# A new order of turns, unnormalised memory exponentials and refilled seams in a two-layer decoder kernel

## The diff under test

It does four things. The urgency of a stage gets a term by layer (`PULL`), and the lead of the earlier streams goes from 2.0 to 2.47. In memory attention the exponentials are transposed and multiplied with the values before they are normalised; the reciprocals are widened by ScalarE (`rw`), turned to features-first by two matmuls with the identity (`spread`), and multiplied in by VectorE (`on`), while GpSimd's product is gone. The normalisations' epsilon addition goes from VectorE to GpSimd, and the ternary layer has one scalar operation less. At the end of part one the last turned weights use another bank, and the first stream's query projection is done there; early in part one the NF4 scale codes are worked out in two steps instead of one.

```diff
-HOP, LEAD = 0.15, 2.0
+HOP, LEAD = 0.15, 2.47
+PULL = {"lin": -1.9, "ffn": -2.0, "fat": 4.2, "mem": 6.8, "mem0": 0.6}
+EARLY_ONCE = ["lin_q"]
...
+            if i == ROUND_CODES:
+                round_codes()
...
         for q in range(2):
             pe.wait_ge(wt_ready, 3 + q)
+            if q == 1:
+                pe.wait_ge(early_xt, 2)
...
-                    last = nc.tensor.transpose(bank[q].bitcast(BF16)[0:rows, at:at + P], src, g.identb[:, :])
+                    last = nc.tensor.transpose(bank[TURN_W3[q]].bitcast(BF16)[0:rows, at:at + P], src, g.identb[:, :])
             last.then_inc(wt_full, 1)
+
+        pe.wait_ge(early_loaded, 16 * len(g.early_loads))
+        for m in range(KT):
+            for k in range(KT):
+                nc.tensor.matmul(bank[1][:, m * S:(m + 1) * S], g.wq0[:, k, m * P:(m + 1) * P], g.first_xt[0][:, k, :],
+                                 start=k == 0, stop=k == KT - 1)
...
-        return [f"{layer}_stats DVE .66 {after}", f"{layer}_aggr DVE .16", f"{layer}_eps DVE .08", f"{layer}_pow POOL .67",
+        return [f"{layer}_stats DVE .66 {after}", f"{layer}_aggr DVE .24", f"{layer}_eps POOL .2", f"{layer}_pow POOL .67",
...
-                                         "pn POOL 1.86", "pt PE 1.02", "pte ACT .92", "o PE .58", "ote ACT .36")]
+                                         f"pt PE 1.02 mem{t}_exp", "pte ACT .92", "o PE .58", "ote ACT .36",
+                                         f"rw ACT .45 mem{t}_rd", "spread PE .46", f"on DVE .33 mem{t}_ote mem{t}_spread")]
...
-                nc.gpsimd.tensor_tensor(by_head(s), by_head(s), den[s][:, t, :].unsqueeze(2).broadcast_to([P, XH, M]),
-                                        ALU.mult).then_inc(mem_pn[t], 1)
...
+                inverse = den[s][:, t, :].rearrange("p (r k c) -> p k r c", k=KT, c=4)
+                for k in range(KT):
+                    last = nc.scalar.activation(
+                        xt[s][:, t, k * P:(k + 1) * P].rearrange("p (r c e) -> p r c e", c=4, e=XD),
+                        inverse[:, k].unsqueeze(3).broadcast_to([P, 2, 4, XD]), ACT.Copy)
+                last.then_inc(mem_rwide[t], 1)
...
+            elif part == "on":
+                dve.wait_ge(mem_oraw[t], n[s])
+                dve.wait_ge(mem_spread[t], n[s])
+                cols = ot[s][:, :, t * P:(t + 1) * P]
+                nc.vector.tensor_tensor(cols, cols, PA[s][:, KT * P:2 * KT * P].rearrange("p (k n) -> p k n", k=KT),
+                                        ALU.mult).then_inc(mem_o[t], 1)
...
+            elif part == "spread":
+                pe.wait_ge(mem_rwide[t], n[s])
+                for k in range(KT):
+                    last = nc.tensor.matmul(PA[s][:, (KT + k) * P:(KT + k + 1) * P], xt[s][:, t, k * P:(k + 1) * P],
+                                            g.ident[:, :], start=True, stop=True)
+                last.then_inc(mem_spread[t], 1)
...
-    urgency = lambda b, i: rest[i] + (max(rest) if b < STREAMS else 0.0) + LEAD * (STREAMS - b % STREAMS)
+    pull = [PULL.get(name.partition("_")[0], 0.0) for name in names]
+    urgency = lambda b, i: rest[i] + pull[i] + (max(rest) if b < STREAMS else 0.0) + LEAD * (STREAMS - b % STREAMS)
```

More of the change, by code:

```diff
@@ L277, in attention_part @@
     FIRST_A, FIRST_B = 6, 2
+    TURN_W3 = (0, FIRST_A)
     NF_REP = 12
@@ L316, in later_head @@
         return c % NP == k and (not known(i) or i // NP >= 1) and runs(i, 0)
-    MASKS, CODES, SUM_ABS, TERNARY, HIDDEN, ROUNDING = 2, 3, (4, 5), 7, 8, (7, 8)
+    MASKS, CODES, ROUND_CODES, SUM_ABS, TERNARY, HIDDEN, ROUNDING = 2, 3, 4, (4, 5), 7, 8, (7, 8)
     LIN_MAX, KV_MAX, LIN_ALL, LIN_SCALE, KV_HI = 1, (6, 7), 9, 10, FIRST + ROUNDS * BODY
@@ L684, in _ @@
                 last = nc.scalar.activation(g.w3t[0:rows, k, :],
-                                            bank[q].bitcast(BF16)[0:rows, k % 3 * D:(k % 3 + 1) * D], ACT.Copy)
+                                            bank[TURN_W3[q]].bitcast(BF16)[0:rows, k % 3 * D:(k % 3 + 1) * D],
+                                            ACT.Copy)
             last.then_inc(wt_ready, 1)
@@ L831, in scale_codes, with round_codes @@
             chain(nc.vector.tensor_tensor(qs[:, :, :], cen[:, :, :], wide(qf), ALU.mult))
+        def round_codes():
+            wide = lambda t: t[:, :].unsqueeze(2).broadcast_to([RB, 3, SUPER])
             after_chain()
@@ L962, in preparation @@
                 nc.vector.reciprocal(trec[:, :], g.tscale[:, :]).then_inc(tern, 1)
-                nc.vector.tensor_scalar(g.tscale255[:, :], g.tscale[:, 1:2], 1.0 / 255.0, None, ALU.mult)
+                nc.vector.tensor_scalar(g.tscale_root[:, :], g.tscale[:, 0:1], float(255.0 ** -0.5), None, ALU.mult)
             if i == MASKS:
@@ L1325, in norm_sems @@
     def norm_sems(name):
-        return {k: sem(f"{name}_{k}") for k in ("veps", "rstd", "xn", "xt_full", "xt_ready", "added")}
+        return {k: sem(f"{name}_{k}") for k in ("mv", "veps", "rstd", "xn", "xt_full", "xt_ready", "added")}
     lin, ffn, fat, mem, ter = (norm_sems(k) for k in ("lin", "ffn", "fat", "mem", "ter"))
@@ L1348, in streams_part @@
     two = lambda k: [sem(f"mem_{k}{t}") for t in range(ST)]
-    mem_s_full, mem_max, mem_sub, mem_exp, mem_sum, mem_rden, mem_pn = (
-        two(k) for k in ("s_full", "max", "sub", "exp", "sum", "rden", "pn"))
-    mem_pt_full, mem_pt, mem_o_full, mem_o = (two(k) for k in ("pt_full", "pt", "o_full", "o"))
+    mem_s_full, mem_max, mem_sub, mem_exp, mem_sum, mem_rden, mem_spread = (
+        two(k) for k in ("s_full", "max", "sub", "exp", "sum", "rden", "spread"))
+    mem_pt_full, mem_pt, mem_o_full, mem_oraw, mem_o, mem_rwide = (
+        two(k) for k in ("pt_full", "pt", "o_full", "oraw", "o", "rwide"))
     mem_out, mem_go = (sem(f"mem_{k}") for k in ("out", "go"))
@@ L1358, in streams_part @@
     stored = sem("stored")
-    NORM = ["stats", "aggr", "eps", "sh", "xn", "lo"]
+    NORM = ["stats", "aggr", "sh", "xn", "lo"]
     ROWS_BY_SCALAR = ("mem", "ter")
@@ L1398, in streams_part @@
         work += [f"ter{t}_{w}" for w in ("h PE 1.74" + (" ter0_nte ter0_add" if t else ""), "max DVE 1.13", "m0 DVE .12",
-                                         f"relu ACT 1.0 ter{t}_max", f"c0 DVE .24 ter{t}_m0", "c1 DVE .08",
-                                         f"sq ACT 1.04 ter{t}_relu ter{t}_c1", "n DVE .6", "nt PE .45", "nte ACT .91",
+                                         f"relu ACT 1.0 ter{t}_max", f"c0 DVE .24 ter{t}_m0",
+                                         f"sq ACT 1.04 ter{t}_relu ter{t}_c0", "n DVE .6", "nt PE .45", "nte ACT .91",
                                          "out PE .9", "add DVE .4")]
@@ L1429, in stage @@
         def stage(s, name, layer, part):
-            if part == "pow":
+            if part == "eps":
+                ln = norms[layer]
+                pool.wait_ge(ln["mv"], nth_norm(layer, s))
+                inside, eps = (1.0 + 1e-6, LN_EPS * 1e-6) if layer == "mem" else (1.0, LN_EPS)
+                nc.gpsimd.tensor_scalar(rstd[s][:, :], mv[s][:, :, 1], inside, eps, ALU.mult, ALU.add).then_inc(ln["veps"], 1)
+            elif part == "pow":
                 ln = norms[layer]
@@ L1440, in stage @@
                                         ALU.subtract).then_inc(ffn_hl[s], 1)
-            elif part == "pn":
-                t = tile_of(layer)
-                pool.wait_ge(mem_rden[t], n[s])
-                nc.gpsimd.tensor_tensor(by_head(s), by_head(s), den[s][:, t, :].unsqueeze(2).broadcast_to([P, XH, M]),
-                                        ALU.mult).then_inc(mem_pn[t], 1)
             elif name == "lin_bias":
@@ L1478, in stage @@
             elif name == "lin_qt":
-                act.wait_ge(lin_q_full, n[s])
+                if s:
+                    act.wait_ge(lin_q_full, s)
                 for m in range(KT):
@@ L1533, in stage @@
                 nc.scalar.activation(ot[s][:, :, t * P:(t + 1) * P], PA[s][:, 0:KT * P].rearrange("p (k n) -> p k n", k=KT),
-                                     ACT.Copy, scale=g.anykey[:, s:s + 1]).then_inc(mem_o[t], 1)
+                                     ACT.Copy, scale=g.anykey[:, s:s + 1]).then_inc(mem_oraw[t], 1)
+            elif part == "rw":
+                t = tile_of(layer)
+                act.wait_ge(mem_rden[t], n[s])
+                inverse = den[s][:, t, :].rearrange("p (r k c) -> p k r c", k=KT, c=4)
[4 more added lines that the diff above has]
+                last.then_inc(mem_rwide[t], 1)
             elif part == "relu":
@@ L1575, in norm_stage @@
             elif part == "aggr":
-                dve.wait_ge(norm_step[s], s // STREAMS * 2 * len(norms) + 2 * nth - 1)
+                dve.wait_ge(norm_step[s], s // STREAMS * len(norms) + nth)
                 dve.sem_inc(turn, 1)
@@ L1579, in norm_stage @@
                     last = nc.vector.bn_aggr(mv[s][:, t, :], st6[s][:, t, :])
[L1580 to L1589, removed]
+                last.then_inc(ln["mv"], 1)
             elif part == "sh":
```

(27 more changed lines are left out.)

## The program it belongs to

```python
x = x + _L0_attn_ref(_layernorm(x), L0_attn_w_qkv, L0_attn_w_o)
x = x + _L0_xattn_ref(_layernorm(x), ctx_2048, ctx_2048, mask_BxS2_ff1, ...)   # "lin"
x = x + _L0_ffn_ref(_layernorm(x), weight1, weight2, weight3)                  # "ffn"
x = x + _L1_attn_ref(_layernorm(x))                                            # "fat"
x = x + _L1_xattn_ref(_layernorm(x), ctx_2048, mask_BxS2_bk0, ...)             # "mem"
x = x + _L1_ffn_ref(_layernorm(x), c_fc, c_proj)                               # "ter"

def _L1_xattn_ref(hidden_states, memory_tokens, memory_mask, norm_w, wq, wk, wv, wo, wg):
    ...
    attn = jnp.einsum('blhd,bmhd->bhlm', q, k) * scale
    attn = jnp.where(memory_mask[:, None, None, :], attn, -jnp.inf)
    attn = jax.nn.softmax(attn, axis=-1)
    attn = jnp.nan_to_num(attn, nan=0.0)
    out = jnp.einsum('bhlm,bmhd->blhd', attn, v).reshape(B, L, C)
    out = out @ wo.T
    gate = jax.nn.sigmoid(x @ wg.T)
    return gate * out
```

## The kernel as it stood

| | |
|---|---|
| median of 3 runs | 900.31 us (900.07 to 903.2) |
| profiled execution | 902.6 us, its span 900.8 us |
| TensorE busy (matmul) | 848.5 us, 94% |
| VectorE busy | 707.6 us, 79% |
| ScalarE busy | 539.5 us, 60% |
| GpSimd busy | 368.1 us, 41% |
| mean granted TensorE clock | 0.992 |

### One profiled run, no edit

The page is one execution under the profiler, slowest core; times in us unless marked ns, Lnnn a source line. Parts: engine busy times, 40 slices in busy tenths (PEclk is TensorE's granted clock), DMA queues, the critical chain, the costliest instruction groups (busy, mean ns, idle before and its releaser), DMA issues. The chain is left out here.

```text
span 900.8 us, 18714 instructions
## 1 busy us (share of the span) xinstructions
PE 848.5 (94%) x6868; PEld 632.3 (70%) x6868; DVE 707.6 (79%) x1749; ACT 539.5 (60%) x1285; POOL 368.1 (41%) x358
## 2 busy tenths in 40 slices
PE   5898999999999999999999998999978899999786
PEld 3566777777777777777777776877855578787554
DVE  5857887788788877887888584988688879776885
ACT  1764785666566656665666655364567764455576
POOL 6124555555455545544554552162152022522410
PEclk9999999999999999999999998999999999999999
DMA  9144131110111011101100000000000100000001
GB/s 277 47 64 115 23 94 36 37 35 0 35 35 35 0 35 35 35 0 35 35 12 0 1 1 3 1 1 2 0 1 1 36 13 1 1 1 1 1 1 48
DMA packets 34723, 25.56 MB, mean 28 GB/s; under 512 B 9492, under 2 KB 31596, under 8 KB 34668
## 3 DMA queue, kind: packets, MB, share of 16 engines
q1 hardware_dynamic: 34380, 24.56, 10.7%
q10 hardware_dynamic: 288, 0.26, 0.1%
HBM read 22.65 MB, written 2.17 MB: 28 GB/s over the span
## 5 line engine op out<-in xcount | busy, mean ns | idle before, releaser
L505 POOL CAST exp_hi<-exp_scores 128x1024 f16<-128x1024 f32 x64 | 67.0, 1046 | 200.4 <-ACT exp_scores L640 200.4
L75 PE MATMUL banks<-value_out_hi,xn_t_hi 128*128 128x256 f16 x512 | 140.3, 274 | 3.6 <-DVE X L1040 3.4
L640 ACT ACTIVATE exp_scores<-banks,exp_bias,unscale 128x256 f32<-128x256 f32 x256 | 141.0, 560 | 2.1
L77 PE MATMUL banks<-value_out_hi,xn_t_lo 128*128 128x256 f16 x512 | 140.3, 274 | 0.0
L76 PE MATMUL banks<-value_out_lo,xn_t_hi 128*128 128x256 f16 x512 | 140.2, 274 | 0.0
L507 POOL TENSOR_TENSOR exp_lo<-exp_scores,exp_hi 128x1024 f16<-128x1024 f32 x64 | 136.4, 2132 | 5.1
L1136 PE MATMUL banks<-qk 128*128 128x256 f32 x512 | 121.1, 379 | 0.1
L1040 DVE SCALAR_TENSOR_TENSOR X<-banks,colsum,X 128x256 f32<-128x256 f32 x256 | 106.2, 478 | 12.8 <-DVE colsum L1031 11.4
L576 ACT ACTIVATE qk<-banks 128x512 f32<-128x512 f32 x128 | 76.3, 600 | 64.3 <-PE banks L77 64.2
L1136 PEld LDWEIGHTS banks<-qk 128*128 128x128 f32 x512 | 97.2, 190 | 19.0 <-issue 0.2
L1005 DVE TENSOR_REDUCE neg_rowmax<-banks 128x4 f32<-128x1024 f32 x64 | 78.2, 1222 | 28.6 <-PE banks L1136 28.5
(11 more groups left out here) (256 smaller groups left out, 1962.5 us busy)
## 6 DMA issues: line engine op xcount, KB each, us to landing
head_weights<-in_wqkv_d SPq DMA_DIRECT2D x32, 128.0 KB, 3.8
weight_absmax_rows<-across_partitions SPq DMA_DIRECT2D x15, 256.0 KB, 4.2
X<-in_x_d SPq DMA_DIRECT2D x4, 512.0 KB, 7.7
head_weights<-in_wqkvt_d SPq DMA_DIRECT2D x16, 128.0 KB, 3.7
head_weights<-in_w_o_d SPq DMA_DIRECT2D x16, 128.0 KB, 3.6
out<-X SPq DMA_DIRECT2D x8, 256.0 KB, 2.1
ternary_then_kv_and_rows<-in_c_fc_d SPq DMA_DIRECT2D x1, 1024.0 KB, 8.8
ternary_then_kv_and_rows<-in_c_proj_d SPq DMA_DIRECT2D x1, 1024.0 KB, 8.8
```

The lines of the kernel that those rows point to most:

```text
L75: nc.tensor.matmul(out, lhs[0], rhs[0], start=first, stop=False)
L77: return nc.tensor.matmul(out, lhs[1], rhs[0], start=False, stop=last)
L505: nc.gpsimd.tensor_copy(probh[:, s1_.par], prob[:, s1_.par]).then_inc(exph_ready, 1)
L640: last = nc.scalar.activation(prob[:, s1_.par, t, :], sc_ps[t // ST][:, t % ST, :], ACT.Exp, bias=nbias[:, t:t + 1], scale=unscale[:, s1_. ...
```

## Expected

The prediction took TensorE to bound most of the streams' part, with latency counting only in the memory stretches. Its terms, -6 + 4 - 1 - 4 - 3 = -10 us, gave 890 us, range 882 to 898.

## Measured

The edit saved 1.5% of the run time.

The changed kernel takes 887.5 us (885.8 to 891.6, 4 runs) against 900.75 us: a ratio of 0.9846, 95% interval 0.9816 to 0.9876. The profiled execution took 885.8 us, its span 884.0 us (before: 902.6 and 900.8).

The account below looks back on a forecast made before the run.

Parts of the forecast that it names:

- the seam: Where part one meets the eight streams: eight projection matmuls moved before the barrier, where TensorE waits anyway; 3 us less.
- the lighter VectorE: VectorE loses 32 epsilon additions (9.3 us) and gains 16 products estimated at 0.35 us; 1 us less counted.
- The shorter chain: Streams' memory attention: row sum, reciprocal and GpSimd's product leave the chain from exponential to transpose; 6 us back.
- 4 us of new TensorE work: Memory attention: 32 more f32 matmuls at 276 ns, 8.8 us, half of it in present holes; 4 us added.
- The new order: Streams' memory stretches: attention pulled forward recovers 4 us of the 20 us that TensorE misses there.
- The prediction's own way to the other side: Streams: new matmuls fall where TensorE is full, turns block engines, only 3 us return: 906 us; slower by over 0.5%: 0.06.
- The split of the scale codes: Early in part one: scale codes worked out in two steps instead of one; counted as nothing.

## Review

### Why the prediction held, and where it missed

The prediction was 890 us, 882 to 898; 887.5 us was measured. The direction and the range were right, the largest pieces only partly.

**The main cause.** About half of the gain of 13.2 us is a pair: the memory chain without the row sum, the reciprocal and GpSimd's product, together with the order of turns that pulls attention forward. With both, and nothing else changed, the kernel took 896.9 us against 903.1 us, a gain of 6.2 us; in the eight streams' part the time fell from 347.8 to 342.7 us, a gain of 5.1 us. Alone the short chain gave 1.3 us there (346.5 us) and the order cost 8.1 us (355.9 us). With the old chain put back and everything else changed, the streams' part took 352.4 us and not 339.2 us, and the kernel 900.4 us, hardly less than the 903.1 us of the kernel before measured beside it. Part one and the seam do not depend on the streams: those edits alone gave 896.3 us against 901.7 us, 5.3 us. The rest comes with the lighter VectorE.

**The shorter chain: 6 us back, 4 us of new TensorE work.** The mechanism was right, and the net of 2 us was near the measured 1.3 us: TensorE idled 8.0 us less and worked 6.7 us more. That the sizes came out so near is in part luck. The prediction let half of 8.8 us of new work fall into holes, so on the same footing it had 10.4 us less idling and 8.8 us more work, both too much. The 8.8 us were 32 matmuls at 276 ns, the mean length of a transpose's record. But the records overlap: 128 transposes at 276 ns filled 16.7 us, 0.13 us each. And the new matmuls stand in the profile of the kernel after as 64 records (of 292 ns), two for each f32 matmul, where a transpose has one. Half the records at twice the cost nearly cancel.

**The new order: 4 us back.** The number is right over the short chain (346.5 to 342.7 us, 3.8 us), too low where VectorE is lighter as well (345.3 to 339.2 us, 6.1 us), and wrong as a term of its own: over the old chain the order costs 8.1 us. The step that treated chain and order as separate terms of a sum failed. The prediction's own way to the other side, that changed turns block one in-order engine behind another, is just what the order does alone: two waits of 3.9 us on GpSimd's product, and behind the first of them a granted clock of 0.57 for 4 us.

**The lighter VectorE: 1 us.** Moving the epsilon additions to GpSimd and dropping one ternary operation gave 1.2 us over the short chain (346.5 to 345.3 us) and 3.5 us over chain and order (342.7 to 339.2 us). The term was right for the first and too small for the kernel as it now is. The new products on VectorE took 0.41 us each and not 0.35 us.

**The seam: 3 us.** Measured 3.9 us between the kernels before and after, and 3.3 us between the means of four traces each, for a reason that the prediction gave only in part. The timeline of TensorE at the seam, kernel before:

```profile
541.12 0.95 PE L1266 MATMUL banks<-ident_bf,nf_table 128*128 128x128 bf16 x12
545.16 6.74 PE L1748 MATMUL banks<-ternary_then_kv_and_rows,wq 128*128 128x256 f32 x16 [3.10 <-PEq L2001]
```

and kernel after:

```profile
537.79 0.61 PE L1277 MATMUL banks<-ident_bf,nf_table 128*128 128x128 bf16 x6 [0.53 <-ACT ternary_then_kv_and_rows L672]
538.34 1.99 PE L1283 MATMUL banks<-ternary_then_kv_and_rows,wq 128*128 128x256 f32 x8
541.73 1.97 PE L1772 MATMUL banks<-ternary_then_kv_and_rows,wq 128*128 128x256 f32 x8 [1.40 <-PEq L2035]
```

The same 16 records took 6.74 us behind the 3.10 us of idling and 1.99 + 1.97 = 3.96 us now: 2.8 us come from the clock, which no longer falls to its lower level, and only 1.2 us from waiting (3.10 against 0.53 + 1.40 us). The prediction took its 3 us from moving eight matmuls, priced at the low clock, into the wait; that the eight behind the barrier would run at the full clock was not in it. The Trainium skill, page "TensorE: Matmul & The Clock Gate", section "What's actually happening", says that the clock is throttled by default and that activity of the engine releases it; the trace agrees, with 0.50 after the idling before and 1.00 here.

**The split of the scale codes: counted as nothing.** This was the clear miss. It is worth about 2 us by the medians, an estimate (5.3 us for part one and seam together, less 3.3 us for the seam), and 4.9 us between the means of four traces each, which mostly caught executions that were short for their kernel with the split and long for it without. The prediction counted the term as nothing without giving a reason, though in the windows from 74 to 86 us of the kernel before TensorE waited 2.8 us for a residual addition queued on VectorE behind two roundings of 1.06 and 2.17 us, and then had a granted clock of 0.79. Those roundings took 0.20 and 0.21 us once they were split off into the next step, behind the residual addition. Before, GpSimd ran a cast of 1.04 us and a subtraction of 2.13 us in just the moments in which they stood.

By the medians the sum came out at 13.2 us and not 10. The 2.5 us more from the lighter VectorE and the 2 us of the split, less what the chain fell short, are about that.

### What to carry to other kernels

An order of turns and the lengths of the stages that it arranges are one setting: the order that gained 3.8 us over the short chain cost 8.1 us over the long one, and the short chain without that order gave next to nothing, so neither should be judged, or thrown out, alone. When work moves off the waiting chain onto the bounding engine, count both sides from that engine's idle and busy time: here 8.0 us of idling bought with 6.7 us of work. Price new matmuls from the busy time of a whole group and its count of records, not from the mean length of one. Look for single short instructions that last many times their usual length, and for the granted clock just behind a wait: both mark holes that cost more than the wait's own line says. And before a single trace is taken for the size of a change, see where its execution lies among the others of its kernel.

### What the runs showed of the hardware

Some small VectorE instructions stand still while GpSimd works on large tiles. The two roundings took 1.06 and 2.17 us beside GpSimd's 1.04 and 2.13 us, and 0.20 and 0.21 us with GpSimd idle. Others are not held: in the kernel after, the four residual additions, which read a PSUM bank, took 1.66 us beside GpSimd's cast and subtraction, as they did in the kernel before with GpSimd idle, and a reciprocal that ran beside the subtraction took 0.17 us. In the kernel with only the exponentials changed the codes came 1.6 us later, and the lot fell on another instruction, a product of two tiles in SBUF:

```profile
74.73 2.17 DVE L831 TENSOR_TENSOR nf_q<-nf_centered,nf_qf 88x96 bf16<-88x96 bf16 x1
76.93 0.21 DVE L833 TENSOR_SCALAR nf_q_rounded<-nf_q 88x96 f32<-88x96 bf16 x1
77.17 0.21 DVE L835 TENSOR_SCALAR nf_q_rounded<-nf_q_rounded 88x96 f32<-88x96 f32 x1
```

against this GpSimd row of the same run:

```profile
74.66 2.12 POOL L507 TENSOR_TENSOR exp_lo<-exp_scores,exp_hi 128x1024 f16<-128x1024 f32 x1
```

It ended at 76.90, GpSimd at 76.78. The Trainium skill, page "SBUF — State Buffer", section "Who interferes with whom", says that VectorE and GpSimd share a port pair as an exclusive lock, that a `tensor_scalar` in a two-port mode contends for it, and so does an operation with two SBUF inputs while GpSimd reads SBUF, and that whichever starts second is blocked until the first ends. Both kinds of victim, and their ends, agree with it; in which mode the roundings ran no trace here shows.

A stop of TensorE can cost more than itself: 3.10 us of idling at the old seam was followed by a granted clock of 0.50 for 5 us, and a stall of 3.9 us with the new order over the old chain by 0.57 for 4 us. The stop of 1.40 us at the new seam was not: the clock stayed at 1.00.
